# One PSUM bank for layer 2 and the spread probabilities of each pair, and one mixed stage of tails and spreads a step

## What was changed

Layer 2 and the spreads, which had two banks each, share four banks, one for each pair: layer 2 in columns 0 to 199, the spread in columns 200 to 399. All four tails and then all four spreads run in one stage of a step. Layer 2's heads run as eight matmuls of 200 columns instead of four of 400. ScalarE evicts layer 2 in two halves, banks 0 and 1, then 2 and 3, while VectorE pools from banks 2 and 3 and then from 0 and 1; a new semaphore (`pool_half`) keeps the two off each other's banks. Layer 2's heads of the next octet wait for both. VectorE evicts one side of layer 1's heads in every octet, ScalarE the other. The softmax of a group is masked one step later than before, in the step of its exponential, and normalised one step later. VectorE's wait for the second load of constants moves from before its first layer 1 eviction to its first masking. After the last layer 2 the order of the last spreads and poolings is changed, and VectorE normalises group 14.

```diff
-        h2_ps = psum("h2_ps", [128, 2, 512])
-        share_ps = psum("share_ps", [128, 2, 512])
+        pair_ps = psum("pair_ps", [128, PAIRS, 512])
...
+        def normalised_at(step):
+            return [k for k in range(GROUPS) if step == MOST * (k + 1) + 3]
+
+        def shared_by(step):
+            return max(0, min(step, LAST + 1) - SHARE_LAG + 1)
+
+        def shared(g, p):
+            if g <= LAST_MIXED:
+                return pair_ps[:, p, SHARED_AT:SHARED_AT + T]
+            if g <= LAST_MIXED + 2:
+                at = T * (g - LAST_MIXED - 1)
+                return pair_ps[:, p, at:at + T]
+            at = T * (g - LAST_MIXED - 3)
+            return (head_ps[:, 0], head_ps[:, 1], tail_ps, out_ps)[p][:, at:at + T]
...
             def layer2_heads(g):
                 pe.wait_ge(h1_act, g + 1)
-                pe.wait_ge(h1_dve, dve_heads(g + 1))
-                if g < LAST:
-                    wait(pe, h2_ready, 2 * g)
+                pe.wait_ge(h1_dve, g + 1)
+                wait(pe, h2_ready, 2 * g)
+                wait(pe, pool_ready, shared_by(g))
                 if g == 0:
                     pe.wait_ge(rest_in, 16)
                     pe.wait_ge(bias_ready, 2)
-                for s in range(SIDES):
-                    for r in range(2):
-                        half = slice(HALF * r, HALF * (r + 1))
-                        nc.tensor.matmul(
-                            layer2_banks(g)[HALF * s:HALF * (s + 1), r, 0:2 * T], w2_head[half],
-                            h1[half, g % H1_SLOTS, s], start=True, stop=True, skip_group_check=True)
-
-            def layer2_tails(g, col):
+                for col in range(2):
+                    for s in range(SIDES):
+                        for r in range(2):
+                            half = slice(HALF * r, HALF * (r + 1))
+                            nc.tensor.matmul(
+                                pair_ps[HALF * s:HALF * (s + 1), 2 * r + col, 0:T], w2_head[half],
+                                h1[half, g % H1_SLOTS, s, col], start=True, stop=True, skip_group_check=True)
+
+            def layer2_tails(g):
                 pe.wait_ge(tail_ready, g + 1)
-                if col == 1:
-                    pe.wait_ge(h2_done, 2 * g + 1)
-                    pe.wait_ge(h2_ready, 2 * g + 1)
-                for r in range(2):
-                    p = 2 * r + col
+                for p in range(PAIRS):
                     rows = slice(QUAD * p, QUAD * (p + 1))
-                    last = nc.tensor.matmul(layer2_banks(g)[:, r, T * col:T * (col + 1)], w2_tail[rows],
-                                            tails[rows, g % TAIL_SLOTS], start=False, stop=True,
-                                            skip_group_check=True)
+                    last = nc.tensor.matmul(pair_ps[:, p, 0:T], w2_tail[rows], tails[rows, g % TAIL_SLOTS],
+                                            start=False, stop=True, skip_group_check=True)
                 last.then_inc(h2_done, 1)
             def layer3(g):
...
                         start=o == 0, stop=o == MOST - 1)
                 last.then_inc(logit_done, 1)
-            def share_out(g, pairs):
+            def share_out(g):
                 k, o = g // MOST, g % MOST
                 if g == 0:
                     pe.wait_ge(share_ready, 1)
-                if k < GROUPS - 2:
+                if k < GROUPS - 1:
                     pe.wait_ge(prob_ready, k + 1)
                 else:
-                    pe.wait_ge(prob_act, k - GROUPS + 3)
-                wait(pe, pool_ready, g if g <= LAST_MIXED else g - 1)
-                if g == LAST_MIXED + 1:
-                    pe.wait_ge(h2_ready, 2 * LAST)
-                if g == LAST_MIXED + 2:
-                    pe.wait_ge(h2_ready, 2 * LAST + 2)
-                if 0 in pairs and g <= LAST_MIXED + 1:
-                    pe.wait_ge(share_done, 2 * g + 1)
-                for p in pairs:
+                    pe.wait_ge(prob_act, 1)
+                for p in range(PAIRS):
                     rows = slice(QUAD * p, QUAD * (p + 1))
-                    last = nc.tensor.matmul(shared(g)[p], share[rows, o].rearrange("j s e -> j (s e)"),
-                                            prob[rows, k % 2], start=True, stop=True)
-                last.then_inc(share_done, len(pairs) // 2)
+                    last = nc.tensor.matmul(shared(g, p), share[rows, o].rearrange("j s e -> j (s e)"),
+                                            prob[rows, k % 2], start=True, stop=True, skip_group_check=True)
+                last.then_inc(share_done, 1)
             biases()
             for step in range(OCTETS + 1):
...
                     layer1_heads(step)
                 if step >= 1:
                     layer2_heads(step - 1)
-                    layer2_tails(step - 1, 0)
+                    layer2_tails(step - 1)
                 if step >= SHARE_LAG:
-                    share_out(step - SHARE_LAG, (1, 3))
+                    share_out(step - SHARE_LAG)
                 if step >= 2:
                     layer3(step - 2)
                 if step < OCTETS:
                     layer1_tails(step)
-                if step >= 1:
-                    layer2_tails(step - 1, 1)
-                if step >= SHARE_LAG:
-                    share_out(step - SHARE_LAG, (0, 2))
-            share_out(LAST_MIXED + 1, (1, 3))
             layer3(LAST)
+            pe.wait_ge(pool_ready, LAST_MIXED + 1)
+            share_out(LAST_MIXED + 1)
+            share_out(LAST_MIXED + 2)
+            share_out(LAST_MIXED + 3)
+            share_out(LAST_MIXED + 4)
...
-            def layer2_out(g, col):
-                act.wait_ge(h2_done, 2 * g + 1 + col)
-                wait(act, logit_done, g - H2_SLOTS + 1)
-                pairs = h2[:, g % H2_SLOTS].rearrange("p (r c) t -> p r c t", r=2)
-                nc.scalar.activation(pairs[:, :, col], layer2_banks(g)[:, :, T * col:T * (col + 1)],
+            def layer2_out(g, r):
+                if r == 0:
+                    act.wait_ge(h2_done, g + 1)
+                    wait(act, share_done, shared_by(g + 1))
+                    wait(act, logit_done, g - H2_SLOTS + 1)
+                else:
+                    wait(act, pool_half, shared_by(g + 1))
+                nc.scalar.activation(h2[:, g % H2_SLOTS, 2 * r:2 * r + 2], pair_ps[:, 2 * r:2 * r + 2, 0:T],
                                      ACT.Relu, bias=b2_col).then_inc(h2_ready, 1)
...
             for step in range(OCTETS):
                 if step >= 2:
+                    layer2_out(step - 2, 0)
                     layer2_out(step - 2, 1)
-                for k in softmax_at(step):
+                if step >= 1:
+                    tails_out(step - 1)
+                heads(step)
+                for k in masked_at(step):
                     exponentials(k)
-                heads(step)
-                if step >= 1:
-                    layer2_out(step - 1, 0)
-                tails_out(step)
+            layer2_out(LAST - 1, 0)
             layer2_out(LAST - 1, 1)
+            tails_out(LAST)
             exponentials(GROUPS - 2)
             layer2_out(LAST, 0)
-            normalised(GROUPS - 2)
             layer2_out(LAST, 1)
             exponentials(GROUPS - 1)
             normalised(GROUPS - 1)
...
-            dve.wait_ge(rest_in, 16)
...
             def masked_scores(k):
+                if k == 0:
+                    dve.wait_ge(rest_in, 16)
...
             def pool_keys(g):
-                dve.wait_ge(share_done, 2 * g + 2)
+                dve.wait_ge(share_done, g + 2 if g in (LAST_MIXED + 1, LAST_MIXED + 3) else g + 1)
                 wait(dve, pool_ready, g - 1)
-                for p in range(PAIRS):
+                for p in (2, 3, 0, 1):
+                    if p == 0 and g <= LAST_MIXED:
+                        dve.wait_ge(h2_ready, 2 * (g + SHARE_LAG - 1) + 1)
                     last = nc.vector.tensor_tensor_reduce(
-                        out=product[:, g % 2, p], in0=shared(g)[p], in1=keys[:, g, p], scale=1.0,
+                        out=product[:, g % 2, p], in0=shared(g, p), in1=keys[:, g, p], scale=1.0,
                         scalar=0.0, op0=ALU.mult, op1=ALU.add, accum_out=pooled[:, g, p:p + 1])
+                    if p == 3:
+                        last.then_inc(pool_half, 1)
                 last.then_inc(pool_ready, 1)
             for step in range(OCTETS):
                 if step > SHARE_LAG:
                     pool_keys(step - 1 - SHARE_LAG)
-                for k in softmax_at(step):
+                for k in normalised_at(step):
                     inverse(k)
                     normalised(k)
-                if not act_has_both(step):
-                    heads(step)
-                for k in logits_at(step):
+                for k in masked_at(step):
                     masked_scores(k)
+                heads(step)
             pool_keys(LAST_MIXED - 1)
+            masked_scores(GROUPS - 2)
```

(57 more changed lines are left out.)

## What the kernel has to compute

```python
q = jnp.broadcast_to(query[:, None, :], keys.shape)
din_all = jnp.concatenate([q, keys, q - keys, q * keys], axis=-1)      # B x 200 x 256
h = jax.nn.relu(jnp.einsum('btd,dh->bth', din_all, W1) + b1)           # 80 units
h = jax.nn.relu(jnp.einsum('btd,dh->bth', h, W2) + b2)                 # 40 units
logits = jnp.einsum('btd,dh->bth', h, W3) + b3
mask = (jnp.arange(T)[None, :] < seq_len[:, None])[:, None, :]
scores = jax.nn.softmax(jnp.where(mask, scores, MASK_VAL), axis=-1)    # scores: logits, transposed
out = jnp.squeeze(jnp.matmul(scores, keys), axis=1)
return jnp.concatenate([out, query], axis=-1)
```

## Where the time went without the edit

| | before |
|---|---|
| time, median of 3 (range) | 137.54 us (137.2 to 137.72) |
| profiled execution: time, span of the slowest core | 136.99 us, 135.2 us |
| spans of the cores | 133.9 to 135.2 us |
| granted TensorE clock, mean of a core | 0.979 to 0.990 |
| TensorE busy in the span | 126.3 us (93%) |
| VectorE, ScalarE, GpSimd busy | 74.1, 91.9, 70.1 us |
| TensorE busy from 30 to 118 us | 87.95 of 88.0 us |
| VectorE, ScalarE busy from 30 to 118 us | 52.95, 68.24 us |
| one pooling instruction, mean | 362 ns, 116 recorded |
| an octet's four pooling instructions | start 0.29 us apart; the last read-out starts 1.15 us after the first begins and takes 0.08 us |
| chain that ended last: TensorE, DMA, VectorE | 86%, 5%, 4% |

### One profiled run, no edit

One profiled execution on the slowest core, in us unless ns is written; L12 is line 12 of the kernel. 1 busy time (PEld: TensorE's weight loads), 2 busy tenths in 40 slices (PEclk: granted clock), 3 DMA queues, 4 the chain that ended last, 5 costly groups with the idle time before them and its releaser, 6 DMA issues.

```text
span 135.2 us, 4860 instructions; the slowest of 8 cores (133.9 to 135.2 us)
## 1 busy us (share of the span) xinstructions
PE 126.3 (93%) x1814; PEld 66.0 (49%) x1814; DVE 74.1 (55%) x383; ACT 91.9 (68%) x224; POOL 70.1 (52%) x82
## 2 busy tenths in 40 slices
PE   5969999999999999999999999999999999999750
PEld 2234545555555555555555555455555554554430
DVE  1622225284755656565738384665655564836784
ACT  4044667677868687778787777868687777877320
POOL 0099999999856574747485856657472000000000
PEclk9999999999999999999999999999999999999975
DMA  3989842334344434443333433444440000000000
GB/s 94 238 270 307 291 140 67 109 121 117 112 121 128 121 126 121 119 123 114 109 94 84 123 115 114 121 126 121 128 141 5 0 0 22 5 0 0 0 7 5
DMA packets 5495, 14.06 MB, mean 104 GB/s; under 512 B 992, under 2 KB 1248, under 8 KB 5472
## 3 DMA queue, kind: packets, MB, share of 16 engines
q1 hardware_dynamic: 5472, 13.75, 34.6%
HBM read 13.61 MB, written 0.13 MB: 102 GB/s over the span
## 4 chain that ended last, share of the span: by engine, by line
PE 86%; DMA 5%; DVE 4%; issue 1%; SPq 1%; ACT 1%; DVEq 0%
PE h_ps L299 23%; PE head_ps L261 19%; PE h_ps L287 17%; PE out_ps L310 11%; PE tail_ps L271 8%; PE share_ps L332 6%; DMA c<-rest 5%; DVE product L477 3%; PE head_ps L299 1%; PE h_ps L332 1%; SPq L167 1%; PE head_ps L287 1%; DVE h L445 1%; ACT h L384 0%; ACT prob L397 0%
## 5 line engine op out<-in xcount | busy, mean ns | idle before, releaser
L477 DVE CUSTOM_DVE_ANT_0 product<-share_ps,keys 128x200 f32<-128x200 f32 x116 | 35.6, 362 | 21.0 <-PE share_ps L332 21.0
L384 ACT ACTIVATE h<-h_ps,w 128x400 f32<-128x400 f32 x62 | 37.2, 600 | 13.3 <-PE h_ps L299 9.8
L199 POOL TENSOR_TENSOR w_own<-w_scaled,w_key 128x384 f32<-128x384 f32 x30 | 30.0, 1001 | 24.7 <-PE tail_ps L271 23.7
L299 PE MATMUL h_ps<-tails,c 32*128 32x200 f32 x248 | 37.7, 376 | 0.4 <-ACT h L384 0.3
L369 ACT ACTIVATE h<-head_ps,head_bias 128x200 f32<-128x200 f32 x90 | 32.2, 428 | 8.0 <-PE head_ps L261 8.0
L332 PE MATMUL share_ps<-prob,share 32*128 32x200 f32 x232 | 35.6, 379 | 0.0
L299 PEld LDWEIGHTS h_ps<-tails,c 32*128 32x128 f32 x248 | 19.4, 183 | 30.2 <-issue 30.2
L261 PE MATMUL head_ps<-keys,w_own 64*64 64x200 f32 x512 | 29.0, 342 | 1.3 <-DVE h L445 1.3
L194 POOL TENSOR_TENSOR w_scaled<-w 128x384 f32<-128x384 f32 x30 | 24.9, 829 | 7.2 <-DVE w_own L433 6.0
L287 PE MATMUL h_ps<-h,c 64*64 64x400 f32 x248 | 27.8, 514 | 0.0
L261 PEld LDWEIGHTS head_ps<-keys,w_own 64*64 64x64 f32 x512 | 16.5, 132 | 9.9 <-issue 8.8
(11 more groups left out here) (46 smaller groups left out, 57.6 us busy)
## 6 DMA issues: line engine op xcount, KB each, us to landing
keys<-keys_t SPq DMA_DIRECT2D x32, 400.0 KB, 3.3
w<-first SPq DMA_DIRECT2D x1, 257.5 KB, 3.3
c<-rest SPq DMA_DIRECT2D x1, 230.0 KB, 7.0
query_out<-w SPq DMA_DIRECT2D x1, 64.0 KB, 3.1
pooled_out<-pooled SPq DMA_DIRECT2D x1, 48.0 KB, 1.6
len_i<-lengths SPq DMA_DIRECT2D x1, 8.0 KB, 7.5
pooled_out<-pooled SPq DMA_DIRECT2D x1, 16.0 KB, 1.4
```

The costliest lines, as they stand in the source:

```text
L199: nc.gpsimd.tensor_tensor(w_own[:, g % OWN_SLOTS], w_scaled[:], w_key[:, None, :].broadcast_to(shape), ALU.add).then_inc(own_step, 1)
L299: last = nc.tensor.matmul(layer2_banks(g)[:, r, T * col:T * (col + 1)], w2_tail[rows], tails[rows, g % TAIL_SLOTS], start=False, stop=True ...
L384: nc.scalar.activation(pairs[:, :, col], layer2_banks(g)[:, :, T * col:T * (col + 1)], ACT.Relu, bias=b2_col).then_inc(h2_ready, 1)
L477: last = nc.vector.tensor_tensor_reduce(out=product[:, g % 2, p], in0=shared(g)[p], in1=keys[:, g, p], scale=1.0, scalar=0.0, op0=ALU.mult ...
```

## On the chip

Run time went down by 6.6%.

| | before | after |
|---|---|---|
| time, median | 137.37 us (137.18 to 137.72, 4 runs) | 128.32 us (128.16 to 128.5, 4 runs) |
| ratio, 95% interval | | 0.9339 (0.9313 to 0.9365) |
| span of the profiled core | 135.2 us | 126.2 us |
| TensorE, VectorE, ScalarE busy | 126.3, 74.1, 91.9 us | 116.1, 87.1, 81.4 us |

The account below looks back on a forecast made before the run. TensorE was taken to set the pace. Gains of 8 us in mixed steps, 2 in early steps and 1 at the start, 11 less about 1.5 for waits, made 9.5 us: 128.0 us, range 125.8 to 131.8.

Parts of the forecast that it names:

- In the kernel before TensorE sets the pace, 3.62 us a step with no gap: Steady state before the change: TensorE bounds the kernel, one octet's start to the next taking 3.62 us without idle time.
- One stage of eight matmuls takes 0.9 us where two took 1.22: Tails and spreads of a mixed step: merging two stages into one cuts a step by about 0.3 us.
- TensorE's own step, 3.3 us: Mixed steps after the change: TensorE itself needs about 3.3 us from one layer 2 start to the next.
- The loop through the shared banks just fits, at 3.15 to 3.25 us, so TensorE binds: Layer 2 to pooling's signal after the change: done near 3.15 to 3.25 us, within TensorE's 3.3; step taken as 3.35.
- The sum of the mixed steps: 27 steps with tails and spreads: 8 us gained, less 1 to 1.5 us for waits that show.
- Steps with tails but no spreads gain 0.5 us each, 2 us in all: Four steps before the spreads begin: one of two tail stages goes, saving 0.5 us each, 2 us in all.
- The wait for the second constant load, 1 us: Kernel start: VectorE's layer 1 work no longer waits for that load, removing 1 us of TensorE's 1.3 us wait.
- The end stays as long: Kernel end, with its softmax and stores: no change in length.
- VectorE's 13 more pairs of evictions: Layer 1 evictions taken back by VectorE: 13 pairs at 0.75 us each, for which it has room.

## Afterwards

### Why the prediction was right, and where a step of it missed

**The main cause.** The change makes one stage of tails and spreads out of two. A step of the middle fell by it from 3.64 us (mean of 26) to 3.40. One stage instead of two is worth time in two ways, and the runs don't say how much each brought.

The first is TensorE's own time. TensorE runs each step's matmuls in stages by tile shape (64x64, 32x128, 128x32), and a step now has three changes of shape instead of four, with the same tails and spreads. That the number of stages costs time is shown with the bank waits taken away (pooling and the eviction of layer 2 cut to 40 of 200 columns): pulling the combined stage apart again, by putting layer 3 between the tails and the spreads, lengthened the step from 3.22 to 3.57 us with the same matmuls, and the kernel from 119.61 to 130.88 us. These are two changes of shape more, so an estimate is 0.1 to 0.2 us for each. The Trainium skill says in "TensorEngine Tiling (Array Packing)", section "Key Properties", that changing the tiling mode drains TensorE; by that rule, the traces agree: 0.11 us is what layer 3 gains or loses (0.37 against 0.48 us) by whether the next stage has its shape.

The second is a wait for ScalarE in the kernel before, which its profile doesn't show as idle time: TensorE was busy for 87.95 of 88.0 us. The tails came in two halves, ScalarE evicted layer 2 in two halves, and both the second half of the tails and the next octet's layer 2 waited for an eviction (`h2_ready` in the removed lines of the diff). From the timelines of the kernel before:

```profile
13.05 0.61 PE L299 MATMUL h_ps<-tails,c 32*128 32x200 f32 x4 [0.31 <-ACT h L384]
...
72.54 0.90 PE L287 MATMUL h_ps<-h,c 64*64 64x400 f32 x8
...
74.02 0.60 ACT L384 ACTIVATE h<-h_ps,w 128x400 f32<-128x400 f32 x1 [0.49 <-PE h_ps L299]
...
75.41 0.60 ACT L384 ACTIVATE h<-h_ps,w 128x400 f32<-128x400 f32 x1
...
76.15 0.90 PE L287 MATMUL h_ps<-h,c 64*64 64x400 f32 x8
```

ScalarE's first eviction ends at 74.62 us and the second half of the tails starts at 74.76; its second ends at 76.01 and the next layer 2 starts at 76.15: 0.14 us each time. In 59 of the 61 such places of this core's trace the distance is 0.14 to 0.16 us, and it is 0.14 too in the first row, at the start of the kernel, where no other matmuls cover the wait and 0.31 us of it shows. The loop adds up to the step: 0.83 us from layer 2's start to the tails (73.37), then twice 0.65 us until ScalarE starts, 0.60 us of eviction and 0.14 us, together 3.61 us. The steps before the spreads begin last 3.61 us as well, and in them layer 1's heads hold TensorE for 0.84 us until layer 2 starts, where they take 0.73 with free banks. So the kernel before, too, was held to the pace of a loop through its banks. In the steps with spreads TensorE is close to that pace itself when it reaches layer 2: layer 1's heads take 0.73 us there, behind a second mixed stage of 0.67. The combined stage leaves one such wait in a step instead of two.

How long TensorE alone would have needed for a step of before was not measured. An estimate is 3.46 to 3.58 us: stages that no wait held, here and in the kernels with short evictions, take 0.73, 0.78, 0.55, 0.37 and 0.48 us, and the second mixed stage 0.55 if it takes what the first takes, or the 0.67 it took, with tails and spreads starting 0.13 us apart instead of 0.01. The loop's pace, 3.64 us in the mean, lies above either. The kernel before with short evictions would tell the two gains apart; it was not run.

**The forecast, step by step.** 128.0 us was forecast (125.8 to 131.8), 128.32 measured. That it came so near is in part luck: the pace was put down to the wrong thing in both kernels, and the terms were off in opposite directions.

- *In the kernel before TensorE sets the pace, 3.62 us a step with no gap*: not borne out. The step is the loop through ScalarE's two evictions, 3.61 us, and 3.65 in every second step, where ScalarE evicts both sides of layer 1's heads and comes later to layer 2. So the forecast took the whole gain from the length of TensorE's stages, and the loop that the merged stage opened stood nowhere in it.
- *One stage of eight matmuls takes 0.9 us where two took 1.22*: right, 0.88 us. It was read from a place in the kernel before where two rounds of spreads followed each other. The forecast for TensorE's own step, 3.3 us, was slightly high: 3.22 us with the banks free, since layer 2's heads (0.83 to 0.78 us) and layer 1's tails (0.48 to 0.45) also shortened. For layer 2's heads that is no gain from the change of their matmuls: in the two steps of before in which they started clear of ScalarE's eviction (105.36 and 116.34 us) they took 0.78 and 0.79 us.
- *The loop through the shared banks just fits, at 3.15 to 3.25 us, so TensorE binds*: this step failed. The loop is the longer of the two, 3.40 us: from layer 2's start to the first pooling 1.86 us (1.8 forecast), four poolings 1.33 us (1.25; between the second and the third stands 0.1 us for the hand-over of the banks to ScalarE and back), and 0.21 us until layer 2 starts (0.1 to 0.2). With pooling cut to 40 of 200 keys, the step fell to 3.25 us, with the layer 2 eviction cut too, to 3.22. So the wait for the shared banks takes 0.18 us a step, 4.7 us in 26 steps, and 4.0 of that goes with pooling alone; 1 to 1.5 us had been put down for it.
- *The sum of the mixed steps*: 8 less 1.5, so 6.5 us forecast, 5.71 measured. From the mean of 3.64 us to TensorE's own 3.22 the gain was 0.42 us a step instead of 0.3, but the wait for pooling took 0.18 instead of 0.05. That makes 6.34 us in 26 steps; the last step lost 0.63 (3.64 to 4.27 us), as layer 2 of the last octet waits there for pooling with nothing in front.
- *Steps with tails but no spreads gain 0.5 us each, 2 us in all*: right in kind and low in size. Octets 2 to 4 gained 2.00 us in three steps. Two of them fell from 3.61 to 2.88 us, 0.73 each: besides the second stage of tails (0.54 us) the covered wait for ScalarE went, layer 1's heads taking 0.73 instead of 0.84 us and layer 2's 0.79 instead of 0.83. The first of the three fell to 3.08 only, since layer 2 still waited there for ScalarE (its eviction ended at 12.85 us, layer 2 started at 12.99). A fourth such step, that of octet 1, gained 0.9 us more, a wait of 0.3 us for ScalarE included, so the four gave 2.9 us.
- *The wait for the second constant load, 1 us*: mis-sized. With that wait put back, layer 1 of octet 1 started 0.45 us later by the medians of the cores. VectorE's own eviction of octet 0 still holds TensorE for 0.7 us, so only the rest of the 1.3 us was to be had.
- *The end stays as long*: right, +0.18 us. VectorE's 13 more pairs of evictions found room, as forecast: it went from 74.1 to 87.1 us busy, and idle time before pooling is still 20 us.

What the change trades is thus one loop for another: the one through ScalarE's two evictions, 3.61 to 3.65 us, for the one through VectorE's pooling, 3.40 us, with TensorE's own time at 3.22 us below it. The two banks each that layer 2 and the spreads had before kept pooling out of the loop, and not ScalarE. The Trainium skill ("PSUM — Partial Sum Buffer", section "PSUM bank collisions raise a hardware error") lets no two engines touch one bank in the same quadrant at the same time, which is why layer 2 must wait for pooling although the two use different columns; no run here tried such an overlap, the trace shows only the order that the semaphores keep and the 0.21 us behind it.

### What to carry to other kernels

Before TensorE's work is cut, look for what holds its pace, even where it is busy all the time. A wait can hide under matmuls that are still running: a constant distance between another engine's end and TensorE's start in every step is its sign (0.14 us behind ScalarE and 0.21 us behind VectorE's last read-out here), all the more where the durations round the loop add up to the step. Shortening that engine's work in an experiment gives the price of the wait; do so on the kernel before as well as on the kernel after.

Then count the changes of tile shape in a step and the time from one stage's start to the next, not the matmuls: a stage of two or four short matmuls took 0.54 to 0.55 us here, one of eight 0.88. When buffers are merged to bring stages together, add up the new loop (producer, the wait, consumer, hand-over) with the hand-over as measured, and compare it with the engine's own step, since the longer one sets the pace.

### What the runs showed of the hardware that was not expected

- A stage of tails on two row groups took as long (0.54 us) as one of tails and spreads on four (0.55 us) in the kernel before, so filling idle row groups was free there, while a second round on the same row groups cost 0.33 us more (0.88 us, in the kernel after). That the steps of before took 3.61 us both without and with spreads doesn't show it, as a loop through ScalarE held both.
- The granted clock fell early in the kernel on one core of eight, and the length of the wait ahead of it doesn't tell which. With the early wait put back, core 1 waited 1.72 us, its granted clock was then 0.65 and 0.67 in the windows up to 15 us, and its step of octet 1 took 4.13 us instead of 2.54; core 0 waited 1.62 us and core 7 waited 2.25 us, and both kept 1.00. The cause stays open.
